# Gates of four tiles turned by one transpose, and bias products in 96 rows

**Profile.** The page is one execution under the profiler, slowest core; times in us unless marked ns, Lnnn a source line. Parts: engine busy times, 40 slices in busy tenths (PEclk is TensorE's granted clock), DMA queues, the critical chain, the costliest instruction groups (busy, mean ns, idle before and its releaser), DMA issues.

```text
span 437.0 us, 7453 instructions
## 1 busy us (share of the span) xinstructions
PE 421.7 (96%) x2488; PEld 366.0 (84%) x2488; DVE 344.1 (79%) x1087; ACT 183.4 (42%) x361; POOL 170.7 (39%) x200
## 2 busy tenths in 40 slices
PE   7999999999999999999999999999999998888897
PEld 5778888878898989788898898788988798877786
DVE  6799996898997677989958788899685757365785
ACT  4745554442364456332724343326253342333130
POOL 1556469631054103410437425103420345526555
PEclk9999999999999999999999999999999999999899
DMA  8991999930011310000112100001106635302296
GB/s 280 401 322 72 258 281 279 278 91 2 0 48 50 98 49 1 0 2 0 49 49 86 61 1 1 2 0 38 61 1 181 206 99 157 122 24 98 74 257 211
DMA packets 30373, 46.87 MB, mean 107 GB/s; under 512 B 2696, under 2 KB 24480, under 8 KB 29824
## 3 DMA queue, kind: packets, MB, share of 16 engines
q1 hardware_dynamic: 25984, 35.75, 27.0%
q0 software_dynamic: 3360, 9.85, 7.7%
q10 hardware_dynamic: 992, 0.81, 0.6%
HBM read 22.74 MB, written 23.65 MB: 106 GB/s over the span
## 4 chain that ended last, share of the span: by engine, by line
PE 82%; DVE 10%; issue 3%; another core or an unknown queue 2%; ACT 1%; POOL 1%; DMA 1%; DVEq 0%; ACTq 0%; POOLq 0%
PE D L710 24%; PE G L710 21%; PE U L710 21%; PE M L710 9%; PE D L741 1%; DVE rows L1506 1%; DVE mid L1492 1%; DVE carry_gain L1730 1%; PE M L858 1%; DMA rows<-x 1%; PE M L833 1%; DVE gamma L1732 1%; DVE mid_lo L1371 1%; PE M L733 1%
## 5 line engine op out<-in xcount | busy, mean ns | idle before, releaser
L710 PE MATMUL D<-w_hi,mid_hi 128*128 128x256 f32 x260 | 74.2, 285 | 1.0 <-DVE mid_lo L1371 0.9
L710 PE MATMUL D<-w_hi,mid_lo 128*128 128x256 f32 x260 | 73.5, 283 | 0.0
L710 PE MATMUL D<-w_lo,mid_hi 128*128 128x256 f32 x260 | 73.5, 283 | 0.0
L1111 ACT ACTIVATE mid<-G 128x512 f32<-128x512 f32 x64 | 37.6, 594 | 74.5 <-PE G L710 40.3
L1506 DVE SCALAR_TENSOR_TENSOR rows<-D,weight,rows 128x256 f32<-128x256 f32 x128 | 53.9, 475 | 9.9 <-remote 5.1
L1492 DVE TENSOR_TENSOR mid<-mid,U 128x512 f32<-128x512 f32 x64 | 42.7, 683 | 23.8 <-PE U L710 10.9
L553 POOL TENSOR_TENSOR w_lo<-w_raw,w_hi 128x512 fp32r<-128x512 f32 x35 | 49.9, 1456 | 23.6 <-ACT w_hi L1080 12.0
L1080 ACT ACTIVATE mid_hi<-mid 128x512 fp32r<-128x512 f32 x64 | 39.8, 631 | 36.9 <-DVE mid L1492 35.3
L1371 DVE TENSOR_TENSOR mid_lo<-mid,mid_hi 128x512 fp32r<-128x512 f32 x64 | 50.0, 801 | 4.7 <-ACT mid_hi L1080 3.3
L710 PEld LDWEIGHTS D<-w_hi,mid_hi 128*128 128x128 f32 x260 | 49.8, 191 | 3.0 <-issue 2.3
L710 PE MATMUL G<-xT_hi,w_hi 128*128 128x512 f32 x126 | 50.4, 400 | 0.3 <-POOL w_lo L553 0.2
(11 more groups left out here) (369 smaller groups left out, 957.2 us busy)
## 6 DMA issues: line engine op xcount, KB each, us to landing
sorted_rows<-weighted SPq DMA_DIRECT2D x8, 1542.0 KB, 18.9
stage<-sorted_rows SPq DMA_DIRECT2D x31, 128.5 KB, 2.1
w_raw<-weights SPq DMA_DIRECT2D x2, 1280.0 KB, 14.2
w_raw<-weights SPq DMA_DIRECT2D x2, 1024.0 KB, 22.7
rows<-x SPq DMA_DIRECT2D x7, 256.0 KB, 3.1
w_raw<-weights SPq DMA_DIRECT2D x2, 768.0 KB, 8.7
part<-rows SPq DMA_DIRECT2D x12, 128.0 KB, 2.2
sums_gate<-part SPq DMA_DIRECT2D x3, 512.0 KB, 4.8
```

Of the source, the lines that this page charges most:

```text
L710: ins = nc.tensor.matmul(out_ap, a, b, start=(first and n == 0), stop=(last and n == 3 * len(pairs) - 1))
L1111: nc.scalar.activation(mid[:, c, :], GU[2 * c][:, :], ACT.Silu).then_inc(silu_ready, 1)
```

**Timings so far.**

| what | value |
|---|---|
| time, median of 3 (lowest to highest) | 437.83 us (436.84 to 438.25) |
| the profiled execution: its time, its span | 438.78 us, 437.0 us |
| PE (TensorE matmul) busy | 421.7 us, 96% |
| DVE (VectorE) busy | 344.1 us, 79% |
| ACT (ScalarE) busy | 183.4 us, 42% |
| POOL (GpSimd) busy | 170.7 us, 39% |
| chain that ended last: PE, DVE | 82%, 10% of the span |

**Task.**

```python
logits = jnp.einsum('td,ed->te', xf, gate_w)
top_w, top_i = jax.lax.top_k(logits, TOPK)               # 2 of E = 8
top_w = jax.nn.softmax(top_w.astype(jnp.float32), axis=-1).astype(x.dtype)
gates = jnp.zeros((T, logits.shape[-1]), dtype=x.dtype)
gates = gates.at[jnp.arange(T)[:, None], top_i].set(top_w)
y = jnp.einsum('td,edo->eto', xf, expert_w) + expert_b[:, None, :]
out = jnp.einsum('te,eto->to', gates, y)
...
x = x + _L1_attn_ref(...) + _L1_ffn_ref(...)
```

**Patch.** The three copies of the gates now stand at 8 columns each, in 32 columns per tile, so that four tiles fill 128 columns and one transpose turns them all. ScalarE copies the four bands of 32 partitions out of PSUM side by side onto partitions 0 to 31 of `gatesT`; GpSimd clears `gatesT` (96 rows) ahead of it in each group, since the product still runs over 96 rows. The bias parts stand at rows 0, 8 and 16. GpSimd takes the low part of all 96 rows in place, and a transfer on SyncE's queue copies 8 rows of it into `bias_w`. The two matrices that overwrite the bias tile (`make_means`) are made after that transfer, inside GpSimd's scan of group 0.

```diff
--- before.py
+++ after.py
@@ -38,7 +38,8 @@
 SCANS = 4
 PAIRS = E // 2
 JOBS = PAIRS * TILES
-BIAS_ROWS = (0, 32, 64)
+BIAS_PARTS = 3
+BAND = P // TILES
 BIAS_K = 96
 
 LN_EPS = 1e-5
@@ -149,8 +150,8 @@
         r_at = nc.sbuf_base
         r_half = sb("r_half", [P, GT])
         gatesT = nc.alloc_sbuf_tensor_at("gatesT", [BIAS_K, GT], F32R, offset=r_at)
-        gates_row = sb("gates_row", [P, TILES * BIAS_K])
-        gates_wide = gates_row[:, :].rearrange("p (t c) -> p t c", t=TILES)
+        gates_row = sb("gates_row", [P, 248])
+        gates_wide = gates_row[:, 0:P]
         chosen = gates_row[:, 0:(TILES + 1) * E].rearrange("p (t e) -> p t e", e=E)
         chosen_ahead = gates_row[:, 40:40 + (TILES + 1) * E].rearrange("p (t e) -> p t e", e=E)
         place = gates_row[:, 80:80 + TILES * E].rearrange("p (t e) -> p t e", e=E)
@@ -261,6 +262,8 @@
         gamma_loaded = sem("gamma_loaded")
         bias_loaded = sem("bias_loaded")
         bias_made = sem("bias_made")
+        bias_placed = sem("bias_placed")
+        gatesT_cleared = sem("gatesT_cleared")
         routers_ready = sem("routers_ready")
         routed = sem("routed")
         x_loaded = [sem(f"x_loaded{h}") for h in range(2)]
@@ -450,8 +453,8 @@
             load_chunk(6)
             sp.dma_start(down_factors[:, :, :], lora_down[:, :, :]).then_inc(lora_down_loaded, 16)
             sp.wait_ge(bias_made, 1)
-            for row in BIAS_ROWS:
-                sp.dma_start(bias_raw[row:row + E, :], bias[:, :]).then_inc(bias_loaded, 16)
+            for n in range(BIAS_PARTS):
+                sp.dma_start(bias_raw[n * E:(n + 1) * E, :], bias[:, :]).then_inc(bias_loaded, 16)
             for c in range(7, len(CHUNKS)):
                 if CHUNKS[c] not in JOINED:
                     load_chunk(c)
@@ -465,6 +468,9 @@
             for e in range(E + 1):
                 empty = sorted_rows[e * REGION:min((e + 1) * REGION, E * REGION + P), :].rearrange("(n p) d -> p n d", p=P)
                 sp.dma_start(empty, weighted[0][:, 0:1, :].broadcast_to([P, empty.shape[1], D + 1])).then_inc(cleared, 16)
+
+            sp.wait_ge(bias_made, 3)
+            sp.dma_start(bias_w[E:2 * E, :].bitcast(F32), bias_raw[E:2 * E, :]).then_inc(bias_placed, 16)
 
             def store_part(g):
                 for t in range(TILES):
@@ -577,14 +583,19 @@
             pool.wait_ge(bias_loaded, 16 * 3)
             nc.gpsimd.tensor_copy(bias_w[:, :], bias_raw[0:BIAS_K, :]).then_inc(bias_made, 1)
             pool.wait_ge(bias_made, 2)
-            row = BIAS_ROWS[1]
-            nc.gpsimd.tensor_tensor(bias_w[row:row + E, :], bias_raw[row:row + E, :],
-                                    bias_w[row:row + E, :].bitcast(F32), ALU.subtract).then_inc(bias_made, 1)
-            pool.wait_ge(bias_made, 3)
-            nc.gpsimd.memset(bias_raw[:, :], 1.0 / P).then_inc(bias_made, 1)
-            pool.wait_ge(bias_made, 4)
-            nc.gpsimd.affine_select(out=ahead, in_=ahead, compare_op=ALU.is_gt, fill=0.0, base=0, pattern=[[1, P]],
-                                    channel_multiplier=-1).then_inc(bias_made, 1)
+            nc.gpsimd.tensor_tensor(bias_raw[0:BIAS_K, :].bitcast(F32R), bias_raw[0:BIAS_K, :],
+                                    bias_w[:, :].bitcast(F32), ALU.subtract).then_inc(bias_made, 1)
+
+            def make_means():
+                pool.wait_ge(bias_placed, 16)
+                nc.gpsimd.memset(bias_raw[:, :], 1.0 / P).then_inc(bias_made, 1)
+                pool.wait_ge(bias_made, 4)
+                nc.gpsimd.affine_select(out=ahead, in_=ahead, compare_op=ALU.is_gt, fill=0.0, base=0, pattern=[[1, P]],
+                                        channel_multiplier=-1).then_inc(bias_made, 1)
+
+            def clear_gatesT(g):
+                pool.wait_ge(att_out, at(g, KC, KC))
+                nc.gpsimd.memset(gatesT[:, :].bitcast(F32), 0.0).then_inc(gatesT_cleared, 1)
 
             def scan_add(g):
 
@@ -593,6 +604,8 @@
                     pool.wait_ge(scan_normed, at(g, TILES, t + 1))
                     nc.gpsimd.tensor_tensor(scan_part[:, t, :], scan_part[:, t, :], gamma[:, :], ALU.mult)\
                         .then_inc(scan_scaled, 1)
+                if g == 0:
+                    make_means()
                 for t in range(TILES):
                     pool.wait_ge(scan_scaled, at(g, TILES, t + 1))
                     if t % 2 == 0:
@@ -676,6 +689,7 @@
                         nc.gpsimd.iota(tile_id, pattern=[[1, 32]], base=0, channel_multiplier=0,
                                        allow_small_or_imprecise_dtypes=True).then_inc(ids_made, 1)
                     scatter(g)
+                    clear_gatesT(g)
                     if g == 0:
                         split_low(WHERE["o"], FIRST_MATS)
                     att_low(g)
@@ -683,6 +697,7 @@
                         split_low(FIRST_MATS, MATS)
             for u in range(UNITS):
                 return_rows(u)
+            clear_gatesT(LAST)
             for n in range(RINGS):
                 pool.wait_ge(made_stored[n], stored_by(UNITS, n))
             for g in range(LAST):
@@ -923,10 +938,7 @@
                 pe.wait_ge(gates_ready, at(g, 1, 1))
                 if g < LAST:
                     pe.wait_ge(place_ready, g + 1)
-                for t in range(TILES):
-                    ins = nc.tensor.transpose(late_banks(g)[0][0:BIAS_K, t * P:(t + 1) * P], gates_wide[:, t, :],
-                                              ident[:, :])
-                ins.then_inc(gatesT_ps, 1)
+                nc.tensor.transpose(late_banks(g)[0][:, 0:P], gates_wide, ident[:, :]).then_inc(gatesT_ps, 1)
 
             def project_o(g):
                 need("o")
@@ -1200,7 +1212,10 @@
 
             def gates_out(g):
                 act.wait_ge(gatesT_ps, at(g, 1, 1))
-                copy(gatesT[:, :], late_banks(g)[0][0:BIAS_K, :]).then_inc(gatesT_ready, 1)
+                act.wait_ge(gatesT_cleared, at(g, 1, 1))
+                for t in range(TILES):
+                    ins = copy(gatesT[0:BAND, t * P:(t + 1) * P], late_banks(g)[0][t * BAND:(t + 1) * BAND, 0:P])
+                ins.then_inc(gatesT_ready, 1)
 
             def att_norm(g, c):
                 act.wait_ge(gain_ready, at(g, 1, 1))
@@ -1637,8 +1652,8 @@
             def spread_gates(g):
 
                 back(v.memset(gates_wide, 0.0))
-                parts = gates_wide.rearrange("p t (n c) -> p t n c", n=len(BIAS_ROWS))[:, :, :, 0:E]
-                for n in range(3):
+                parts = gates_wide.rearrange("p (t n c) -> p t n c", t=TILES, c=E)
+                for n in range(BIAS_PARTS):
                     ins = v.tensor_copy(parts[:, :, n, :].bitcast(F32R), gates[:, :, :])
                 back(ins)
                 low(parts[:, :, 2, :].bitcast(F32R), gates[:, :, :], parts[:, :, 2, :].bitcast(F32R))\
```

**Effect.** Run time went up by 2.1%.

| what | before | after |
|---|---|---|
| time, median (lowest to highest) | 437.64 us (436.31 to 438.77) | 446.32 us (444.74 to 449.18) |
| ratio to before | 1 | 1.0207 (95% interval 1.0183 to 1.0230) |
| span of the profiled execution | 437.0 us | 445.5 us |
| PE busy | 421.7 us | 423.8 us |
| chain that ended last: PE, SPq | 82%, not in it | 73%, 10% |

The kernel is slower by 8.7 us (446.32 - 437.64). A transfer on SyncE's queue (SPq) now stands in the chain that ended last, where before there was none.

What follows compares the result with a forecast made beforehand. The prediction took TensorE to bound the kernel where the change acts, around the group 0 to 1 turn and the gates' transposes. 437.8 + 8.6 - 1.3 = 445.1 us, plus some tenths for restart: 445.4 us, range 442.3 to 448.6.

Steps and rivals of the forecast that it cites:

- That mechanism: Group 0's scan: GpSimd waits for the small transfer behind nine clears, so additions start near 94.9 us, not at 85.13 us.
- The gain of the transposes: Gates' transposes on TensorE: one remains of four, about 0.11 us for 0.44 us per group, giving back about 1.3 us.
- The small transfer: Bias rows on SyncE's queue, taken as first in, first out behind nine clears: lands near 94 us.
- The delay of VectorE and the normalized rows: Group 0: VectorE's last weighted addition moves from 87.49 to about 96.5 us, 9 us later; the normalized rows move with it.
- TensorE's stall: At the transposes of the normalized rows, 93.85 us before: TensorE stalls for 8 to 9 us.
- A slow restart: TensorE after the stall: some tenths of a microsecond added, taking 445.1 us to 445.4 us.
- ScalarE's four short copies: Copies of the gates on ScalarE, four in place of one: should fit into waits, counted as zero.
- GpSimd's clearing: Clearing on GpSimd: should fit into waits, counted as zero.
- Nothing later gives that back: After its stall of 8 to 9 us TensorE is the busy engine, so none of the loss is recovered.

**Why the prediction held, and where its terms were off.**

The main cause of the 8.7 us: GpSimd waits 10.54 us for an 8 KB transfer that stands behind nine clears on SyncE's queue, and this wait stands ahead of the scan's additions of group 0, which VectorE and then TensorE need next. With the wait alone put behind the additions, the kernel took 0.9967 of the time of before, and with the transfer alone put on ScalarE's queue 0.9979, against 1.0207 with the change as it was. That mechanism was forecast: 445.4 us, measured 446.32 us.

- The gain of the transposes was put at 1.3 us, 0.33 us in each of four groups. That held: 0.11 us of the chain and not 0.44 us.
- The small transfer was expected to land near 94 us, because a queue was taken as first in, first out. It landed at 93.61 us: SyncE came to it 7.8 us after its operand was ready, and 8.09 us passed from issue to landing. Issued on ScalarE's queue at 77.70 us it landed by 84.51 us, with the DMA engines as full.
- The delay of VectorE and the normalized rows was put at 9 us and TensorE's stall at 8 to 9 us. The rows came 8.52 us late (101.47 us, before 92.95 us), and TensorE spent this in two pauses, 5.20 us ahead of the router's products and 0.82 us ahead of the transposes, and in matmuls between them at half clock.
- A slow restart was put at some tenths of a microsecond. This term was too small: the granted clock was 0.50 after the pause, and that cost 1.16 us: with matmuls that serve nothing put into TensorE's two pauses the clock stayed at 1.00, and TensorE came that much sooner from the transposes to the products behind them. 8.52 + 1.16 = 9.68 us is how late TensorE was at the end of the turn.
- ScalarE's four short copies were counted as zero, because they should fit into waits. That step missed. A copy of 128 columns took 0.27 us, nearly half of the 0.58 us for 512 columns, so four take 1.10 us; they stand ahead of the second half of the attention's norm, whose low part had come only just in time before. The copies moved that part by 0.53 us, and TensorE waited 0.82 us for it in group 1; the rest is the chain ahead of the copies, which was later than TensorE by then, and why is open. In the kernel with GpSimd's wait put behind the additions, TensorE waited 0.52 us for that part, in group 0, and with the copies put behind it as well not at all. Over groups 0 to 2 the lateness beside the transposes' gain grew by 1.1 us, of which the copies explain about half. GpSimd's clearing (0.55 us in each group) was counted as zero too, and no engine waited for it.
- "Nothing later gives that back" was wrong by about 1 us: a pause of 0.87 us ahead of the scan's input products of group 3, in the kernel before, was not there in the kernel after. By the program and the times of the trace it was a wait for VectorE's last additions to group 2's rows, which end at 330.47 us in the kernel before and, 8.75 us later, at 339.22 us in the kernel after.

The terms as measured, 8.52 + 1.16 - 1.32 + 1.1 - 1.0 = 8.46 us, come to the 8.47 us by which TensorE is late at the last products; the prediction's 8.6 - 1.3 and some tenths came to 7.6 us (445.4 - 437.8). The two terms that it missed, the waits of groups 0 to 2 and the pause that vanished, cancel each other, and that is luck; what is left of the difference is the restart.

**What to carry to other kernels.**

Here a small transfer had the latency of what stood ahead of it, in the stream that issues it (7.8 us) and in its queue (8.09 us from issue to landing, and 4 to 5 us to its packets on ScalarE's queue). Ahead of a wait on a transfer, look at what its queue is doing at that time, and put the transfer on an idle queue or wait for it where the engine has nothing urgent left. When an engine that is hardly busy (GpSimd, 39%) gets a wait, look at what it does next: here a wait of 10.5 us ahead of four additions made the rows 8.5 us late for TensorE, and the wait behind them, 2.1 us by then, cost nothing that the time shows. Splitting one copy into four short ones (0.58 and 1.10 us here) is not free on an engine whose next work is nearly late.

**What was not expected of the hardware.**

- After a pause of 5.2 us TensorE came back at a granted clock of 0.50 (1.2 GHz), and was at 1.00 again by 108 us; with matmuls that serve nothing in its pauses it stayed at 1.00. The Trainium skill, page "TensorE: Matmul & The Clock Gate", section "What's actually happening", says that the half clock is the default and that activity releases the full one. The trace agrees, with 0.50 and 1.00 for the same stretch.
- 8 KB issued on ScalarE's queue at 77.70 us moved between 82 and 83 us and had landed by 84.51 us, while the clears filled the 16 DMA engines; on SyncE's queue 8.09 us passed from issue to landing, after 7.8 us (77.74 to 85.52 us) in which SyncE was still issuing the clears.
